# A chunked delta-rule recurrence on one core: its two halves staggered against each other

### What does this kernel compute?

```python
B, S, HID = (4, 512, 512)
NH, DK, DV, KW = (16, 128, 128, 4)
def _delta_rule(q, k, v, a, beta):
    def step(St, inp):
        q_t, k_t, v_t, a_t, b_t = inp
        err = jnp.einsum('bhvk,bhk->bhv', St, k_t) - v_t
        St = a_t[..., None] * St - (b_t[..., None] * err)[..., None] * k_t[:, :, None, :]
        o_t = jnp.einsum('bhvk,bhk->bhv', St, q_t)
        return (St, o_t)
    S0 = jnp.zeros(q.shape[:1] + (q.shape[2], v.shape[3], q.shape[3]), q.dtype)
    _, os_ = lax.scan(step, S0, (qs, ks, vs, as_, bs))
...
x = layernorm(x + attention(x))      # attention: o = delta rule, normed, gated, @ Wo
x = layernorm(x + ffn(x))            # hidden = silu(x @ gate.T) * (x @ up.T), @ down.T
```

### What does the change do?

Half 1 now runs behind half 0. A cycle of the loop works on blocks 0 to 3 of half 0 and on block 3 of the chunk before and blocks 0 to 2 of this chunk of half 1. The state update of half 1 stands between blocks 1 and 2 of half 0, and that of half 0 between blocks 1 and 2 of half 1. The first and the last cycle are written out, with the numbers in `T_PAST` and `D_PAST` to step counters over what they lack. Key products, one bank at a time, stand between a transpose and its cross product and ahead of half 0's state products. `busy` matmuls are issued only ahead of the transposes, two each. Semaphores are per half where the halves' order needs it, VectorE's solve counts on one semaphore, and a copy `ngx` of half 1's last gates lets `ng` be loaded earlier. The loads of the sync queue are put in the new order. Below, removed lines are left out where the kernel above shows them.

```diff
@@ numbering of the banks of TensorE @@
         T_START, T_CH = 12, 32
-        T_GRAM = [4, 9, 12, 13]
-        T_KT = [20, 21, 26, 27]
-        T_XT, T_XT_LAST = [0, 5, 10, 14, 18, 22, 28, 30], [0, 4, 8, 10, 12, 14, 16, 18]
-        t_xt = lambda n, hf, more: (T_XT if more else T_XT_LAST)[2 * n + hf]
-        t_later = lambda hf, more: 2 + (5 if more else 4) * hf
-        t_first = lambda hf: 16 + 8 * hf
-
-
-        D_START, D_CH = 10, 32
-        d_cross = lambda n, hf, more: 26 + hf if n == NBL - 1 and more else 2 * n + hf
-        D_STATE = [6, 10, 16, 22]
-        D_S = [14, 15, 20, 21, 28, 29, 30, 31]
-        D_S_FIRST = [22, 23, 24, 25, 28, 29, 30, 31]
-
-        FILL = [0, 0, 0, 0, 2, 0, 2, 4]
+        T_X = [[0, 9, 12, 20], [15, 25, 29, 5]]
+        T_LATER = [[2, 3], [14, 17]]
+        T_FIRST = [[24, 27], [28, 31]]
+        T_GRAM = [4, 7, 8, 11]
+        T_KT = [18, 19, 22, 23]
+        T_PAST = [{4: 3}, {}, {3: 2, 6: 3, 10: 2, 17: 3, 21: 4, 26: 3, 30: 7}]
+
+
+        D_START, D_CH = 6, 32
+        D_CROSS = [[0, 9, 15, 30], [16, 25, 31, 14]]
+        D_STATE = [17, 21, 1, 5]
+        D_S = [26, 27, 28, 29, 10, 11, 12, 13]
+        D_PAST = [{0: 9, 13: 2}, {}, {16: 9, 25: 5, 31: 15}]
+
+        FIRST, MIDDLE, LAST = range(3)
+        FILL = [2, 2, 2, 2, 2, 2, 2, 2]
...
+        turn = lambda c, n, hf: 2 * NBL * c + [[0, 2, 3, 5], [4, 6, 7, 9]][hf][n] - 1
+        scaled = lambda c, n, hf: 27 * turn(c, n, hf) + 1
...
@@ sync queue @@
+            def cycle(c, p, kind, more2):
+                at, at_d = T_START + T_CH * c, D_START + D_CH * c
+                if kind != FIRST:
+                    sp.wait_ge(s_x[1], solved(c - 1, 3))
+                    load_gb(c, 3)
+                if kind == MIDDLE:
+                    sp.wait_ge(s_tp, at + T_X[1][3] + 1)
+                    load_rr(c + 1, 1 - p)
+                if kind == LAST:
+                    feed_forward_weights()
+                    store_o(c - 1, 1 - p, at_d)
+                    return
+                for j in range(4):
+                    write_gram(c + 1, at + T_GRAM[j], j)
+                compact(c + 1)
+                sp.wait_ge(s_us, 8 * c + 4)
+                load_crow(c, 1)
+                if kind != FIRST:
+                    store_o(c - 1, 1 - p, at_d)
+                sp.wait_ge(s_wv, 2 * c + 2)
+                sp.wait_ge(s_w, 2 * c + 2)
+                load(vt[:, :, :], "vt", c + 1, s_vl)
+                sp.wait_ge(s_gc, 16 * (BL - 1) * (c + 2))
+                sp.wait_ge(s_x[1], solved(c, 0))
+                load_gb(c + 1, 0)
+                sp.wait_ge(s_m, NBL * (c + 1))
+                sp.wait_ge(s_ngx, c + 1)
+                sp.wait_ge(s_sv, scaled(c, 3, 0))
+                sp.wait_ge(s_sv, scaled(c, 1, 1))
+                load(ng[:, :, :], "ng", c + 1, s_ngl)
+                sp.wait_ge(s_x[1], solved(c, 1))
+                load_gb(c + 1, 1)
                 if more2:
                     sp.wait_ge(s_tp, at + T_KT[3] + 1)
                     load_kq(c + 2, p)
                     sp.wait_ge(s_us, 8 * (c + 1))
                     load_crow(c + 1, 0)
+                sp.wait_ge(s_x[1], solved(c, 2))
+                load_gb(c + 1, 2)
...
+            cycle(0, 0, 0, 0, FIRST)
             with eng.Fori(0, NCH // 2 - 1) as i:
+                cycle(i * 2 + 1, i, i + 1, 1, MIDDLE)
+                cycle(i * 2 + 2, i + 1, i + 1, 0, MIDDLE)
+            cycle(NCH - 1, NCH // 2 - 1, NCH // 2, 1, LAST)
...
@@ GpSimd @@
+            def cycle(c, lower, upper, p, kind):
+                at, at_d = T_START + T_CH * c, D_START + D_CH * c
+                more = kind != LAST
+
+                def rescale(n, hf):
+
+                    pool.wait_ge(s_tp, at + T_X[hf][n] + 2)
+                    xx = X[:, HALF * hf:HALF * (hf + 1), 0:BL * (n + 1)]
+                    by = rr[p][:, 0, HALF * hf:HALF * (hf + 1), n + 1:n + 2].broadcast_to([P, HALF, BL * (n + 1)])
+                    tt(xx, xx, by, ALU.mult).then_inc(s_rs[hf], 1)
+
+                less_v(c, at_d - D_CH + D_S[3], 0)
                 with_gates(c, 1)
+                pool.wait_ge(s_rl[p], 32 * lower + 32)
+                rescale(0, 0)
                 if more:
                     pool.wait_ge(s_crl, 32 * c + 16)
+                    pool.wait_ge(s_dp, at_d - D_CH + D_S[3] + 1)
                     decay(0)
+                masked(at + T_LATER[0][1], 1, 0)
+                if more:
                     decay(1)
                 with_gates(c, 2)
+                rescale(1, 0)
                 if more:
+                    decay(2)
+                    decay(3)
+                with_gates(c, 3)
+                rescale(2, 0)
+                less_v(c, at_d + D_S[7], 1)
+                rescale(0, 1)
+                masked(at + T_LATER[1][1], 1, 1)
+                if more:
+                    pool.wait_ge(s_crl, 32 * c + 32)
+                    pool.wait_ge(s_dp, at_d + D_S[7] + 1)
+                    decay(4)
+                    decay(5)
+                    decay(6)
+                rescale(1, 1)
+                if more:
+                    decay(7)
+                    with_gates(c + 1, 0)
+                rescale(2, 1)
+                if more:
+                    masked(at + T_FIRST[0][1], 0, 0)
+                    masked(at + T_FIRST[1][1], 0, 1)
...
@@ ScalarE @@
+                copy_x(at, past, c, 0, 0)
+                key(T_LATER, 1, 0, 0)
+                key(T_LATER, 1, 0, 1)
+                next_gram(0)
+                absolutes(0)
+                if kind != FIRST:
+                    copy_x(at, past, c - 1, 3, 1)
+                next_gram(1)
+                next_gram(2)
+                absolutes(1)
+                copy_x(at, past, c, 1, 0)
+                next_gram(3)
+                absolutes(2)
+                act.wait_ge(s_ngl, 16 * (c + 1))
+                if kind != FIRST:
+                    act.wait_ge(s_sv, scaled(c - 1, 3, 1))
+                nc.scalar.activation(ngx[:, :, :], ng[:, HALF:HB, CH // 2:CH], ACT.Copy).then_inc(s_ngx, 1)
+                copy_x(at, past, c, 2, 0)
+                key(T_LATER, 1, 1, 0)
+                absolutes(3)
+                copy_x(at, past, c, 0, 1)
+                key(T_LATER, 1, 1, 1)
+                if more:
+                    copy_kt(0)
+                    copy_kt(1)
+                absolutes(4)
+                copy_x(at, past, c, 3, 0)
+                if more:
+                    copy_kt(2)
+                    copy_kt(3)
+                    key(T_FIRST, 0, 0, 0)
+                absolutes(5)
+                copy_x(at, past, c, 1, 1)
+                absolutes(6)
+                if more:
+                    key(T_FIRST, 0, 0, 1)
+                    key(T_FIRST, 0, 1, 0)
+                copy_x(at, past, c, 2, 1)
+                absolutes(7)
+                if more:
+                    key(T_FIRST, 0, 1, 1)
...
@@ TensorE @@
+                def products(first, pk):
+
+                    for r in range(2):
+                        pe.wait_ge(s_de, at_d + D_STATE[first // 2 + r] + 4 + 4)
+                        if first == 0:
+                            key(T_FIRST, pk, 0, r, 1 - r)
+                        for j in (first + 2 * r, first + 2 * r + 1):
+                            state_products(at_d, D_S[j], pk, j, past_d.get(D_S[j], 1), fill=0)
+
+                x_transposes(at, past, c, 0, 0)
+                key(T_LATER, p, 1, 0, 0)
+                cross(at, at_d, past_d, c, 0, 0)
+                key(T_LATER, p, 1, 0, 1)
                 if more:
+                    pe.wait_ge(s_kq[1 - p], 32 * upper + 32)
+                next_gram(0)
+                if kind != FIRST:
+                    x_transposes(at, past, c - 1, 3, 1)
+                next_gram(1)
+                if kind != FIRST:
+                    state(at, at_d, 2)
+                next_gram(2)
+                x_transposes(at, past, c, 1, 0)
+                if kind != FIRST:
+                    state(at, at_d, 3)
+                cross(at, at_d, past_d, c, 1, 0)
+                next_gram(3)
+                if kind != FIRST:
+                    products(4, p)
+                else:
                     for j in range(4, 8):
+                        state_products(at_d, D_S[j], p, j, past_d.get(D_S[j], 1))
+                x_transposes(at, past, c, 2, 0)
+                if kind != FIRST:
+                    cross(at, at_d, past_d, c - 1, 3, 1)
+                cross(at, at_d, past_d, c, 2, 0)
+                key(T_LATER, p, 1, 1, 0)
+                x_transposes(at, past, c, 0, 1)
+                key(T_LATER, p, 1, 1, 1)
+                cross(at, at_d, past_d, c, 0, 1)
+                key_transposes(0)
+                key_transposes(1)
+                x_transposes(at, past, c, 3, 0)
+                key_transposes(2)
+                key_transposes(3)
+                if more:
+                    state(at, at_d, 0)
+                    key(T_FIRST, 1 - p, 0, 0, 0)
```

(174 more changed lines are left out.)

292 lines of the change are left out of this document (75 added, 217 removed).

### What did one profiled run look like?

One profiled execution on the slowest core, in us unless ns is written; L12 is line 12 of the kernel. 1 busy time (PEld: TensorE's weight loads), 2 busy tenths in 40 slices (PEclk: granted clock), 3 DMA queues, 4 the chain that ended last, 5 costly groups with the idle time before them and its releaser, 6 DMA issues. The chain is left out here.

```text
span 3008.0 us, 57441 instructions
## 1 busy us (share of the span) xinstructions
PE 2714.6 (90%) x18366; PEld 2291.7 (76%) x18366; DVE 2046.7 (68%) x5887; ACT 1191.7 (40%) x2377; POOL 1441.0 (48%) x1214
## 2 busy tenths in 40 slices
PE   8999999999995888988898988989865898699999
PEld 6888888888885777777787777877754777588887
DVE  5767868767783777777767777677746887533333
ACT  4454454454542222222222222222257876433333
POOL 3545345355365877677767777677622231000000
PEclk9999999999997999899989999899967999899999
DMA  5564664665557544344434444444455552400000
GB/s 123 143 198 134 164 178 136 171 177 141 172 149 250 199 184 184 138 172 175 160 137 184 183 184 178 159 183 183 172 214 196 208 191 106 168 8 10 14 10 14
DMA packets 417363, 454.86 MB, mean 151 GB/s; under 512 B 122496, under 2 KB 367232, under 8 KB 393856
## 3 DMA queue, kind: packets, MB, share of 16 engines
q1 hardware_dynamic: 417152, 452.22, 44.8%
HBM read 321.49 MB, written 131.14 MB: 150 GB/s over the span
## 5 line engine op out<-in xcount | busy, mean ns | idle before, releaser
L355 PE MATMUL pa_ps<-pa_x_hi,pa_w_hi 128*128 128x512 f32 x1296 | 507.5, 392 | 9.6 <-ACT pa_y L298 5.4
L355 PE MATMUL pa_ps<-pa_x_lo,pa_w_hi 128*128 128x512 f32 x1296 | 504.9, 390 | 0.0
L355 PE MATMUL pa_ps<-pa_x_hi,pa_w_lo 128*128 128x512 f32 x1296 | 504.9, 390 | 0.0
L438 DVE SCALAR_TENSOR_TENSOR pa_cv<-pa_y,pa_taps,pa_cv 128x2048 f32<-128x2048 f32 x144 | 355.9, 2472 | 17.8
L748 POOL TENSOR_TENSOR pb_gb<-pb_gb,pb_ng 128x448 f32<-128x448 f32 (+6 forms) x448 | 330.8, 783 | 57.8 <-DMA pb_ng<-scratch_ng 55.9
L1069 DVE TENSOR_TENSOR pb_tmp<-pb_gb,pb_ps 128x112 f32<-128x112 f32 (+6 forms) x1792 | 328.2, 220 | 19.4 <-POOL pb_gb L748 8.1
L1074 DVE TENSOR_TENSOR pb_ps<-pb_ps,pb_tmp 128x112 f32<-128x112 f32 (+6 forms) x1792 | 331.3, 226 | 6.3 <-DVE pb_tmp L1069 3.2
L943 PEld LDWEIGHTS pb_ps<-pb_Gm,pb_XT 128*128 128x128 f32 x2048 | 253.0, 199 | 68.9 <-issue 39.2
L355 PEld LDWEIGHTS pa_ps<-pa_x_hi,pa_w_hi 128*128 128x128 f32 x1296 | 243.6, 188 | 68.0 <-ACT pa_y L298 10.3
L732 POOL TENSOR_TENSOR pb_UT<-pb_UT,pb_crow 128x1024 f32<-128x1024 f32 x120 | 281.8, 2359 | 21.0 <-DMA pb_crow<-scratch_crow 20.3
L355 PEld LDWEIGHTS pa_ps<-pa_x_hi,pa_w_lo 128*128 128x128 f32 x1296 | 243.6, 188 | 51.2
(11 more groups left out here) (191 smaller groups left out, 5453.1 us busy)
## 6 DMA issues: line engine op xcount, KB each, us to landing
pb_crow<-scratch_crow SPq DMA_DIRECT2D x30, 2048.0 KB, 9.6
pb_gb<-scratch_pairs SPq DMA_DIRECT2D x64, 896.0 KB, 8.4
pa_o_ng<-scratch_beta SPq DMA_DIRECT2D x16, 1024.0 KB, 7.9
scratch_ng<-pa_o_ng SPq DMA_DIRECT2D x16, 1024.0 KB, 4.5
scratch_A<-pa_o_A SPq DMA_DIRECT2D x16, 1024.0 KB, 4.5
scratch_vt<-pa_o_vt SPq DMA_DIRECT2D x16, 1024.0 KB, 4.5
scratch_q<-pa_o_q SPq DMA_DIRECT2D x16, 1024.0 KB, 6.9
scratch_g<-pa_o_g SPq DMA_DIRECT2D x16, 1024.0 KB, 8.0
```

Of the source, the lines that this page charges most:

```text
L355: last = nc.tensor.matmul(out, w[:, mat, k, :], xx[:, k, b * S:(b + 1) * S], start=(k == 0 and n == 0), stop=(k == KT - 1 and n == 2))
L438: nc.vector.scalar_tensor_tensor(out=out, in0=yy[:, :, k:k + S], scalar=tap(k), in1=out, op0=ALU.mult, op1=ALU.add).then_inc(s_tap, 1)
```

### How long did it take before?

| | before |
|---|---|
| median of 3 runs | 3010.08 us (3008.52 to 3022.21) |
| profiled execution, its time | 3009.76 us |
| profiled execution, its span | 3008.0 us |
| granted TensorE clock, mean | 0.96 |
| TensorE busy | 2714.6 us (90%) |
| VectorE busy | 2046.7 us (68%) |
| GpSimd busy | 1441.0 us (48%) |
| ScalarE busy | 1191.7 us (40%) |

### Faster or slower?

Faster: a run takes 3.6% less time than it did.

| | median | ratio to before, 95% interval |
|---|---|---|
| before | 3009.3 us (4 runs beside the new kernel) | |
| after | 2904.34 us (2899.86 to 2907.41, 4 runs) | 0.9642 [0.961, 0.9674] |

A forecast was written before the change was run, and what follows sets the result against it. It took TensorE, VectorE and GpSimd, about 62, 61 and 60 us a chunk, as the recurrence's new floor, with half the 15.7 us of waits staying. 3010 - 120 + 15 = 2905 us, range 2825 to 2990 us.

The forecast's parts named there:

- half of VectorE's waits on TensorE: In the recurrence, half of VectorE's 15.7 us a chunk of waiting on TensorE was to go: 8 us gained, 72 in place of 80.
- 120 us over 15 cycles: Gain claimed for the recurrence: 8 us a chunk over some 15 chunks, taken from 3010 us.
- VectorE's long idle times: In the recurrence, ahead of W's start, cross update and state; all said to end on TensorE, 121.6 us in 620 us.
- 2905 us: Predicted time of the whole kernel, 3010 - 120 + 15, with 0.83 for faster by over 0.5%.
- 15 us were taken off: First and last cycle, one half without a partner: an estimated loss of two or three solves with their cross updates.
- The step that failed: In the recurrence, half 1 running behind half 0 was to give VectorE work during its waits, gaining 8 us a chunk.
- a lower floor: Fillers cut from about 45 to 16 a chunk were to lower TensorE's busy time from 71 to about 62 us.
- TensorE's work per cycle: TensorE's busy time in a chunk of the recurrence, said to fall from 71 to about 62 us with fewer fillers.
- The floor: New bound of a recurrence chunk: about 62 us by TensorE, 61 by VectorE, 60 by GpSimd, three in-order engines.
- The rival named: GpSimd's decays, masks and gates or ScalarE's copies come 2 us late at each solve: about 3040 us; slower had chance 0.11.
- The price set on this rival: 2 us late at each of a chunk's eight solves: chunk 81 us or more, kernel about 3040 us; slower had chance 0.11.

### Why was the prediction right in its number and only partly in its reasons?

The main cause, stated outright: in the new order 29 of the 45 constant filler matmuls a cycle can go without TensorE's clock falling (0.98 with 16 of them, where the old order falls to 0.83), and without them a cycle takes 69.5 us in place of 79.2. Neither half of the change does it alone. That the new order keeps the clock because real work stands in the stretches in which TensorE used to wait is argued from the order of the code. The sum of idle time doesn't show it: with no fillers at all the new order left TensorE idle for 85.7 of 620 us at a clock of 0.96, the old order with 16 fillers for 65.5 us at 0.84. The four kernels, with the whole time, the length of a cycle, the granted clock from 1140 to 1940 us, and VectorE's waits on TensorE from 1280 to 1900 us, the three longest rows of them divided by the cycles in that stretch:

| order, fillers a cycle | time | cycle | clock | VectorE waits on TensorE, a cycle |
|---|---|---|---|---|
| old, about 45 (before) | 3009.3 us | 79.2 us | 0.96 | 15.5 us |
| old, 16 | 3113.6 us | 85.5 us | 0.83 | 22.1 us |
| new, about 45 | 3000.2 us | 75.7 us | 0.99 | 11.8 us |
| new, 16 (after) | 2904.3 us | 69.5 us | 0.98 | 5.9 us |

Taking the fillers away costs 6.3 us a cycle in the old order and gains 6.2 us in the new one. Putting in the new order gains 3.5 us a cycle with the old fillers and 16.0 us with the new ones. Of the 3.5 us some 1.8 us are clock: three of the thirteen cycles of the old kernel took 86 us at 0.88, the others behind the first 76.5 to 79.9 us.

Point by point:

- The prediction took half of VectorE's waits on TensorE as gone, 8 us a cycle, and 120 us over 15 cycles. The cycles became 9.7 us shorter and the waits on TensorE 9.6 us: of the right order, and the rows were the right ones to read. It said that VectorE's long idle times all end on TensorE, which isn't quite so: four waits of up to 2.8 us, 10.5 us in 620 us, ended on nothing that the profile shows, and with the change these are 16.6 us.
- That 2905 us was met by 2904.3 us is luck. Over the same 15 cycles the measured 9.7 us make 145.5 us and not 120; the whole gain was 105.0 us, so the ends cost some 40 us where 15 us were taken off. Two errors of 25 us cancelled.
- The step that failed is the one from the cause to that size. The prediction credited the order with hiding the waits, and took the fillers off only as a lower floor. With the order alone, the old fillers kept, the kernel took 3000.2 us and the cycle became 3.5 us shorter. The other 6.2 us came with the fillers' removal: 29 at about 0.22 us, the spacing that two of them in 0.59 us and three in 0.81 us show, are 6.4 us of TensorE's queue, an estimate. And it did not ask what the fillers were for: with them gone in the old order the clock went to 0.83 and the kernel took 3113.6 us. That danger, a fall of the clock once fillers go, the prediction did not weigh at all.
- TensorE's work per cycle was said to fall from 71 to about 62 us. The trace has 720.0 us in 800 us, 62.5 us in a cycle of 69.5, with some matmul records missing; the kernel that differs from it only in the last cycle has 727.6 us, 63.5 us in a cycle of 69.8. That is right within 1.5 us.
- The floor was said to be three engines of about equal load that pass waits to each other. With VectorE's busy time cut by 5.2 us a cycle, the cycle fell only by 0.6 us, from 69.5 to 68.9 us, and the rest came back as waits, 3.8 us more on TensorE and 0.9 us more on GpSimd; TensorE was then busy 92% of the time. So VectorE's 61 us were no floor. Nor was TensorE's sum: at full clock a cycle took 66.2 us with 16 fillers, 66.7 us with none, and 74.2 us with about 45. The cycle stands where TensorE's queue just begins to bind, and what binds it below that is open.
- The rival named was GpSimd's or ScalarE's order coming late. VectorE waited 12.3 us on GpSimd's gates in 620 us, 1.4 us a cycle; this was no threat in the steady cycles. In the last cycle ScalarE's order did come late. The price set on this rival, 81 us a cycle, doesn't come out of the forecast: 2 us at each of eight solves on top of its 72 us make 88 us; near 81 they come only on top of a cycle with no waits at all (80 - 15.7 + 16).
- 15 us were taken off for the first and last cycles. Counted from the fourteenth cycle on, with no gain expected there, the end alone gave back 23.4 us and the start nothing; by the prediction's count of 15 gaining cycles it is the 40 us named above. A part that was not foreseen is ScalarE's wait of 7.49 us for feed-forward weights ahead of a copy on the chain, with TensorE idle for 11.18 us and then at 1.2 GHz. With the sums over these weights moved later, the kernel took 2893.1 us, and the recurrence ended 16.3 us sooner. The rest of the 40 us is open; from the mark in the fourteenth cycle to the next stage's first sums TensorE's granted clock is 0.75, where it was 0.87 in the kernel before.
- With four constants ahead of half 0's state products and the key products behind them, the kernel took 2907.7 us. Four more fillers and the other place came together, with the clock at 1.00 and a full-clock cycle some 1.5 us longer, so what the place is worth stays open; a large part of the 105 us it is not.
- With no filler at all the kernel took 2922.8 us and the cycle 70.3 us at a clock of 0.96 against 0.98. Below 16 fillers the time that TensorE is spared did not come back. The clock is the likely reason, as at full clock the cycle was 66.7 us against 66.2, but that it alone accounts for it is not shown. How long the old order would take with few fillers and the clock held was not tried.

### What carries over to other kernels?

Filler matmuls and the order of the work are one choice: before taking fillers out, read the granted clock of the stretch and ask what real work will stand where they stood; after filling TensorE's gaps with real work, try taking them out; here the new order with all its old fillers was worth 9 of 105 us. A wait of VectorE on TensorE tells that TensorE is late, not why: count what in TensorE's queue is not work. A mean over many cycles mixes clock falls with the cycle's own length: compare cycles at the same granted clock too, as four more fillers looked free in the mean (69.6 against 69.5 us) and cost some 1.5 us at full clock. At the ends of a software pipeline, look for a wait on an unrelated transfer in an in-order engine ahead of a copy that the chain needs.

### What did the runs show of the hardware that was not expected?

- The clock fell to 1.2 GHz in the old order with 16 fillers though no idle time of TensorE in the 30 us ahead was longer than 0.91 us. Ahead of the fall it worked in short bursts, 6.3 to 6.9 us of 8 in four stretches in a row, and the fall hit the dense work that came next. That the row of bursts is the reason is not shown: the old order with its 45 fillers was busy 6.6 to 6.9 us of 8 in five stretches in a row from 1548 to 1588 us, with dense work behind them, all at full clock. The Trainium skill, TensorE: Matmul & The Clock Gate, section "Loop structure matters more than you think", says that the loop nest decides whether matmuls stay at full clock. By that rule, the runs agree, with clocks of 0.83 and 0.98, and 3113.6 and 2904.3 us, at the same number of fillers.
- TensorE's busy share says little here: 718, 716 and 720 us of 800 (the last a little low, for missing records) for kernels with cycles of 79.2, 85.5 and 69.5 us. Fillers and a halved clock both count as busy.
- VectorE waited up to 3.8 us five times in 620 us for nothing that the profile shows ("issue"), once in two cycles, and before the change up to 2.8 us four times; the loop's body is two cycles long, so the loop's turn may be the reason, which was not tested.
